# Attention and FFN part: w2's accumulation interleaved unit by unit with w1's, the w2 tiles and the projections in separate PSUM tiles, the subtraction of whole turns moved from GpSimd to VectorE

### Which function is being tuned?

```python
x = layernorm(x + mamba(x) @ W_out + b_out)      # selective scan, inner width 1024, y @ W_out is the out-projection
x = layernorm(x + softmax(where(mask == 0, -1e9, (x @ wq.T + bq) @ k.T / sqrt(32))) @ v @ wo.T + bo)   # 16 heads, 77 keys
hidden = x @ W1 + b1                             # width 2048
q = hidden + (cos(theta) * w_re + sin(theta) * w_im) * w_im * sin(theta + 0.1 * hidden) * 0.1
x = layernorm(x + relu(q) @ W2 + b2)
```

### What does the change do?

- TensorE: a unit of w2 for both tiles (`second(b, n)`) now stands between the hidden units from unit 3 on; units 4 to 7 of the hidden width come after q and among the scores. x1's transposes come after three hidden units instead of four. The last pieces of w2 stand among the transposes of the probabilities.
- PSUM: w2 keeps `nat`; the out-projection and wo accumulate in `sps`.
- VectorE: it subtracts the whole turns itself (`fraction`), which GpSimd did. The masking is one minimum against a cap instead of a multiplication by `keep` and an addition of `fill` (`softmax_a` before). The norm after wo moves to the head of the next pass, the norm after w2 to behind the low half of x2.
- ScalarE: the two exps have one read-out of a hidden unit between them and no sine; the read-out of the attention's values is split by tile (`values_high`, `values_low` on VectorE).
- SyncE: the store of the output of chunk c-2 comes in pass c, and in the last pass that of the last chunk as well.

The diff of the instruction order and the functions that it uses, cut to its core:

```diff
-            def second(b, t, n0, n1):
-
-                for n in range(n0, n1):
-                    pe.wait_ge(s_actl, b * NU + n + 1)
-                    natural(act16, w_2, NF, t, 2 * n, 2 * n + 2, s_nat["w2"])
+            def second(b, n, tiles=range(NT)):
+
+                pe.wait_ge(s_actl, b * NU + n + 1)
+                for t in tiles:
+                    if n == 0:
+                        pe.wait_ge(s_r["w2"], b * NT)
+                    natural(nat[:, t, :], act16, w_2, NF, t, 2 * n, 2 * n + 2, s_nat["w2"])
+
+            def out_projection(c, t, k0, k1, back):
+                if k0 == 0:
+                    pe.wait_ge(s_yl, c + 1)
+                    if back:
+                        pe.wait_ge(s_r["wo"], (c - 1) * NT + t + 1)
+                natural(sps[:, t, :], y16, w_out, NJ, t, k0, k1, s_nat["outproj"])
...
-                    for n in range(4):
+                    for n in range(3):
                         hidden(b, n)
                 if front:
                     pe.wait_ge(s_x["outproj"], (c + 1) * NT)
                     pe.wait_ge(s_x2l, c)
                     transposes(x1, tr, s_x1tp)
                 if back:
-                    hidden(b, 4)
-                    hidden(b, 5)
+                    hidden(b, 3)
+                    pe.wait_ge(s_wlo, W2_SPLIT)
+                    second(b, 0)
...
                 if back:
-                    hidden(b, 6)
+                    second(b, 1)
                 if front:
                     pe.wait_ge(s_q, (c + 1) * KD)
                     scores(c, 0, batch, (0, 1))
                 if back:
+                    hidden(b, 4)
+                if front:
+                    scores(c, 0, batch, (2, 3))
+                if back:
+                    second(b, 2)
+                if front:
+                    scores(c, 1, batch, (0, 1))
+                if back:
+                    hidden(b, 5)
+                if front:
+                    scores(c, 1, batch, (2, 3))
+                if back:
+                    second(b, 3)
+                    hidden(b, 6)
+                    second(b, 4)
                     hidden(b, 7)
                 if front:
-                    scores(c, 0, batch, (2, 3))
-                if back:
-                    pe.wait_ge(s_wlo, W2_SPLIT)
-                    if front:
-                        pe.wait_ge(s_r["outproj"], (c + 1) * NT)
-                    else:
-                        pe.wait_ge(s_r["wo"], c * NT)
-                    second(b, 0, 0, 3)
-                if front:
-                    scores(c, 1, batch, (0, 1))
-                if back:
-                    second(b, 0, 3, 5)
-                if front:
-                    scores(c, 1, batch, (2, 3))
-                if back:
-                    second(b, 0, 5, 8)
-                    second(b, 1, 0, 2)
-                for t in range(NT):
-                    for half in range(2):
-                        if front:
-                            probs_t(c, t, (2 * half, 2 * half + 1))
-                        if back:
-                            second(b, 1, 2 + 2 * t + half, 3 + 2 * t + half)
-                    if front:
-                        attend(c, t, batch)
-                if back:
-                    second(b, 1, 6, 8)
-                if front:
-                    pe.wait_ge(s_avl, c + 1)
+                    probs_t(c, 0, (0, 1))
+                if back:
+                    second(b, 5)
+                if front:
+                    probs_t(c, 0, (2, 3))
+                if back:
+                    second(b, 6, (0,))
+                if front:
+                    attend(c, 0, batch)
+                    probs_t(c, 1, (0, 1))
+                if back:
+                    second(b, 6, (1,))
+                if front:
+                    probs_t(c, 1, (2, 3))
+                if back:
+                    second(b, 7, (0,))
+                if front:
+                    attend(c, 1, batch)
+                if back:
+                    second(b, 7, (1,))
+                if front:
                     for t in range(NT):
-                        if back:
-                            pe.wait_ge(s_r["w2"], b * NT + t + 1)
-                        else:
-                            pe.wait_ge(s_r["outproj"], (c + 1) * NT)
-                        natural(xa16, w_o, KD, t, 0, KD, s_nat["wo"])
+                        pe.wait_ge(s_avl, c * NT + t + 1)
+                        pe.wait_ge(s_pt, c * 8 + 8)
+                        natural(sps[:, t, :], xa16, w_o, KD, t, 0, KD, s_nat["wo"])
...
+                    deviation("wo", 1, b)
                     act.wait_ge(s_x2tp, c)
                     act.wait_ge(s_hp, b * NF)
                     nc.scalar.activation(x2_16[:, 0, :, :], tr[:, :, :], ACT.Copy).then_inc(s_x2t, 1)
-                if front:
+                    if not (isinstance(c, int) and c == 1):
+                        deviation("w2", 2, b - 1)
+                if not back:
...
                 if back:
-                    for n in range(4):
-                        hid_out(b, n)
-                        if n >= 1:
-                            sine(b, n - 1)
-                        if n >= 2:
-                            relu(b, n - 2)
+                    hid_out(b, 0)
+                    hid_out(b, 1)
+                    if front:
+                        deviation("outproj", 0, c)
+                    sine(b, 0)
+                    hid_out(b, 2)
+                    relu(b, 0)
...
-                    for n in range(4, 6):
-                        hid_out(b, n)
-                        sine(b, n - 1)
-                        relu(b, n - 2)
+                    sine(b, 1)
+                    hid_out(b, 3)
+                    relu(b, 1)
+                    sine(b, 2)
+                    sine(b, 3)
+                    relu(b, 2)
...
+                if back:
+                    hid_out(b, 4)
+                    sine(b, 4)
+                    hid_out(b, 5)
+                    relu(b, 4)
+                if front:
+                    exps(c, 0)
+                if not back:
+                    weights_high(8)
+                if back:
+                    hid_out(b, 6)
+                if front:
+                    exps(c, 1)
+                if not back:
+                    weights_high(9)
+                if back:
+                    sine(b, 5)
+                    sine(b, 6)
+                    relu(b, 5)
+                    hid_out(b, 7)
+                    relu(b, 6)
+                if front:
+                    probs_out(c, 0, (0, 1))
+                if back:
+                    sine(b, 7)
+                if front:
+                    probs_out(c, 0, (2, 3))
+                if back:
+                    relu(b, 7)
+                if not back:
+                    weights_high(10)
+                if front:
+                    values_high(c, 0)
+                    probs_out(c, 1, (0, 1, 2, 3))
+                    values_high(c, 1)
...
-                if back:
+                if back and not front:
                     deviation("w2", 2, b)
-                if front:
-                    deviation("wo", 1, c)
...
                     nc.vector.tensor_scalar(x[:, t, :], x[:, t, :], mv[:, i, t, 0:1], rstd[:, i, t:t + 1],
                                             ALU.subtract, ALU.mult).then_inc(s_x[n], 1)
 
-            def whole_turns(b, n):
+            def fraction(b, n):
 
                 dve.wait_ge(s_h, b * NU + n + 1)
                 nc.vector.tensor_scalar(whole[:, n % 2, :, :], arg[:, n % 3, :, :], ROUND, ROUND, ALU.add, ALU.subtract)\
                     .then_inc(s_wh, 1)
+                dve.wait_ge(s_wh, b * NU + n + 1)
+                nc.vector.tensor_tensor(arg[:, n % 3, :, :], arg[:, n % 3, :, :], whole[:, n % 2, :, :], ALU.subtract)\
+                    .then_inc(s_fr, 1)
...
-                                            keep[:, t:t + 1, :].broadcast_to([P, HU, CTX]), ALU.mult).then_inc(s_sc, 1)
-
-            def softmax_a(c, t):
-
-                base = (c * NT + t) * 3
+                                            cap[:, t:t + 1, :].broadcast_to([P, HU, CTX]), ALU.min).then_inc(s_sc, 1)
+
+            def row_maximum(c, t):
                 dve.wait_ge(s_sc, c * 8 + (t + 1) * LANES)
-                nc.vector.tensor_tensor(pr[:, t, :, :], pr[:, t, :, :], fill[:, t:t + 1, :].broadcast_to([P, HEADS, CTX]),
-                                        ALU.add).then_inc(s_sma, 1)
-                dve.wait_ge(s_sma, base + 1)
                 nc.vector.tensor_reduce(smax[:, t, :], pr[:, t, :, :], AXIS_X, ALU.max).then_inc(s_sma, 1)
-                dve.wait_ge(s_sma, base + 2)
+
+            def less_maximum(c, t):
+                dve.wait_ge(s_sma, c * NT * 2 + 2 * t + 1)
                 nc.vector.tensor_tensor(pr[:, t, :, :], pr[:, t, :, :],
```

(148 more changed lines are left out.)

43 lines of the change are left out of this document (16 added, 27 removed).

### What does the profiler show before the change?

The page is one execution under the profiler, slowest core; times in us unless marked ns, Lnnn a source line. Parts: engine busy times, 40 slices in busy tenths (PEclk is TensorE's granted clock), DMA queues, the critical chain, the costliest instruction groups (busy, mean ns, idle before and its releaser), DMA issues. The chain is left out here.

```text
span 3534.3 us, 49312 instructions
## 1 busy us (share of the span) xinstructions
PE 2971.4 (84%) x18868; PEld 1341.0 (38%) x18868; DVE 2813.4 (80%) x2954; ACT 1938.4 (55%) x3475; POOL 2109.9 (60%) x1117
## 2 busy tenths in 40 slices
PE   5978788788788787887888579998888888888897
PEld 2222222222222222221222155555555566655564
DVE  3999999999999999999999856666666666666664
ACT  4776666667666766676664444444444444444443
POOL 3788988888989889898897422222232233332221
PEclk8999999999999999998996579999999999999999
DMA  3111121111111111111113310000000000000000
GB/s 139 60 38 58 37 66 42 37 54 51 45 57 45 57 45 39 57 47 50 51 40 102 115 60 25 25 25 25 25 19 25 19 13 24 25 25 25 25 8 13
DMA packets 92544, 153.63 MB, mean 43 GB/s; under 512 B 12001, under 2 KB 29025, under 8 KB 91874
## 3 DMA queue, kind: packets, MB, share of 16 engines
q1 hardware_dynamic: 92386, 151.54, 13.5%
HBM read 92.79 MB, written 58.72 MB: 43 GB/s over the span
## 5 line engine op out<-in xcount | busy, mean ns | idle before, releaser
L713 POOL TENSOR_TENSOR h<-h,c_rep 128x1024 f32<-128x1024 f32 x512 | 1199.6, 2357 | 251.0 <-ACT carry L527 250.9
L643 DVE TENSOR_TENSOR_SCAN h<-r_ps,carry,h 128x512 f32<-128x512 f32 x768 | 941.7, 1269 | 27.3 <-ACT r_ps L521 27.1
L521 ACT ACTIVATE r_ps<-r_ps,decay 128x512 f32<-128x512 f32 x1024 | 632.6, 657 | 330.2 <-PE r_ps L295 329.9
L630 DVE TENSOR_TENSOR h<-u_ps,b_rep 128x1024 f32<-128x1024 f32 x512 | 617.9, 1207 | 32.1 <-PE u_ps L306 31.1
L1462 POOL TENSOR_TENSOR units<-units 128x512 f32<-128x512 f32 x128 | 162.4, 1269 | 460.1 <-DVE units L1319 460.1
L306 PE MATMUL u_ps<-dtu,spread 32*128 32x512 f16 x2048 | 334.2, 406 | 109.9 <-DVE h L630 108.8
L295 PE MATMUL r_ps<-dt,spread 32*128 32x512 f16 x2048 | 331.6, 403 | 75.9 <-DVE h L643 63.5
L318 PE MATMUL y_ps<-h,gather 128*32 128x512 f32 x2048 | 302.7, 660 | 89.8 <-POOL h L713 88.7
L643 DVE TENSOR_TENSOR_SCAN h<-r_ps,zero,h 128x512 f32<-128x512 f32 x256 | 314.0, 1270 | 12.1 <-ACT r_ps L521 12.1
L40 PE MATMUL fps<-x,region 128*128 128x256 f16 x1024 | 292.8, 286 | 24.6 <-ACT units L1140 22.2
L42 PE MATMUL fps<-x,region 128*128 128x256 f16 x1024 | 292.3, 285 | 0.0
(11 more groups left out here) (219 smaller groups left out, 6036.7 us busy)
## 6 DMA issues: line engine op xcount, KB each, us to landing
u_t_dram<-u SPq DMA_DIRECT2D x16, 1024.0 KB, 4.8
z_t_dram<-zs SPq DMA_DIRECT2D x32, 512.0 KB, 2.9
uz<-u_t_dram SPq DMA_DIRECT2D x64, 256.0 KB, 3.8
uz<-z_t_dram SPq DMA_DIRECT2D x64, 256.0 KB, 4.4
y_t_dram<-y SPq DMA_DIRECT2D x64, 256.0 KB, 2.3
y_t<-y_t_dram SPq DMA_DIRECT2D x15, 1024.0 KB, 6.1
x_in<-dram_x SPq DMA_DIRECT2D x16, 512.0 KB, 3.5
result<-x SPq DMA_DIRECT2D x16, 512.0 KB, 3.1
```

The source lines that it names most:

```text
L521: nc.scalar.activation(bank, bank, ACT.Exp, scale=decay[:, col:col + 1]).then_inc(s_da, 1)
L630: nc.vector.tensor_tensor(h[:, g % H_GROUPS, o:o + 2, :], u_ps[:, :, :], b_rep[:, c % 2:c % 2 + 1, :].broadcast_to([P, 2, TS]), ALU.mult). ...
L643: nc.vector.tensor_tensor_scan(row, r_ps[:, 2 * (pair % 2) + o, :], row, start, ALU.mult, ALU.add)\
L713: nc.gpsimd.tensor_tensor(rows, rows, c_rep[:, c % 2:c % 2 + 1, :].broadcast_to([P, 2, TS]), ALU.mult)\
```

### How fast was the old version?

| what | value |
|---|---|
| time, median of 3 runs | 3525.56 us |
| the profiled execution, its own time | 3536.19 us |
| its span | 3534.3 us |
| TensorE busy (matmuls) | 2971.4 us, 84% |
| VectorE busy | 2813.4 us, 80% |
| ScalarE busy | 1938.4 us, 55% |
| GpSimd busy | 2109.9 us, 60% |
| mean granted TensorE clock | 0.914 |

### What did the forecast say?

The prediction took TensorE to bound the second phase: 15 passes gaining 6 us each give 90 us, the last pass 6 us more, so 3525.6 - 96 is about 3430 us, between 3370 and 3505 us.

### What happened to the run time?

The kernel now needs 1.6% less time.

| | before | after |
|---|---|---|
| time, median | 3525.49 us (3525.31 to 3526.0) | 3470.07 us (3465.34 to 3473.87) |
| ratio to before | 1 | 0.9842, 95% interval 0.9825 to 0.9859 |
| the profiled execution's span | 3534.3 us | 3472.1 us |
| mean granted clock of TensorE | 0.914 | 0.928 |

The change made the kernel 55 us faster (1.6%). The spans differ by 62.2 us, because the profiled execution of before took 10.7 us more than its median, and that of after 3.8 us more. To place the gain, take ScalarE's read-out of x2's transposes, which starts once in each of the 15 passes that have a front and a back. These are its lines in the view of one source line (durations in ns, then first and last start in us), before first, then after.

The account below looks back on a forecast made before the run.

Parts of the forecast that it names:

- The scores of tile 1 wait 4.8 us for VectorE, because the subtraction of the maximum takes 4.44 us beside GpSimd: Second phase, each pass: TensorE loses 4.8 us before tile 1's scores; the long wait is VectorE's 4.44 us subtraction beside GpSimd.
- The low clock behind that wait costs 3 us a pass: After the scores' wait the granted clock is 0.50 for at least 6 us, costing TensorE 3 us more a pass.
- Hidden and w2 units between the scores take the waits away: Second phase: units placed between the scores give TensorE some 10 us of work where it waited.
- VectorE takes on 8 subtractions, 5 us a pass, loses two additions of the mask, and has idle time for that: VectorE's load: 8 subtractions add an estimated 5 us a pass, two mask additions go, and its idle time suffices.
- New waits of 2 us at unit 0 and 3 us at unit 5: w2: unit 0 waits 2 us behind x1's norm, unit 5 3 us behind both softmaxes, partly given back by the clock.
- 6 us a pass are kept: Of 9.7 us lost a pass about 6 are gained net, over 15 passes 90 us.
- 6 us more in the last pass: Last, shorter pass: w2 fills the waits between hidden units instead of following them, gaining 6 us.

### Why the prediction held in direction and range, and missed in size

In what follows a pass is the part of the loop that works on the front of one chunk and the FFN of the chunk before it; there are 15. The FFN's hidden width and its second product w2 go in eight units, and a unit of w2 can start when VectorE has made that unit's mix and low half. A filler is matmuls that nobody reads.

The change is three changes, and single runs take it apart:

| order of the work | subtraction of whole turns | masking of before | masking as one minimum |
|---|---|---|---|
| before | GpSimd | 3525.5 us | 3432.1 us |
| new | GpSimd | 3475.9 us | 3423.5 us |
| new | VectorE | 3522.3 us | 3470.1 us (the change) |

**The main cause of the 55 us is the masking as one minimum.** With it taken back alone the changed kernel took 3522.3 us, 0.9986 of before; put into the kernel before alone it gave 3432.1 us, more than the whole change. The new order gained 50 us with the old masking, but only 9 us with the new one, and moving the subtraction to VectorE cost 46 to 47 us with either. So with the old masking those two cancel (3522.3 us against 3525.5 us).

In the traces, averaged over 14 passes, a pass has 9.4 us of TensorE waiting and 5.8 us of its work lost to the low clock before, 10.0 and 1.8 us with the change, 10.8 and 4.0 us with the change but the old masking, and 6.5 and 1.8 us with the minimum alone in the kernel before. In the old order the minimum took away mostly one wait and the low clock behind it; in the new one it gave 0.8 us of waiting and 2.2 us of clock, and that clock is in part that behind unit 0 of w2, whose wait of 3.0 us did not change. Why it stays up there with the minimum is not shown.

The prediction of 3430 us, with a range of 3370 to 3505 us, forecast 96 us of gain where 55 came. That the direction held is in part luck: it forecast the gain from the new order, which the move to VectorE used up, and the part that brought the 55 us it counted only as relief for an engine with time to spare.

- *The scores of tile 1 wait 4.8 us for VectorE, because the subtraction of the maximum takes 4.44 us beside GpSimd.* Right for 3.0 of the 4.8 us. With GpSimd's low half of y cut to an eighth the subtraction took 1.44 us, the wait 1.8 us and the kernel 3463.8 us.
- *The low clock behind that wait costs 3 us a pass.* Right in kind, too small. Windows of 3 us show 6.0 us of TensorE work lost to the clock in one pass before, 4.3 of it behind this wait and 1.7 behind a smaller one, and 1.7 us after the change. With a filler in that wait the kernel before took 3484.0 us.
- *Hidden and w2 units between the scores take the waits away.* Right: all four of TensorE's waits of before are gone, though new ones came. But the long one did not need the new order. Leaving out the 1.4 us addition of the mask slid VectorE's subtraction out from under GpSimd's 4.06 us operation, so that it took 1.44 us, and the 4.8 us wait became 0.3 us in the old order.
- *VectorE takes on 8 subtractions, 5 us a pass, loses two additions of the mask, and has idle time for that.* **This is the step that failed.** It treated both as load, when both stand in the chain in front of a wait. The two mask additions were worth 52 us in the new order and 92 us in the old. The subtractions cost 47 us: ahead of the mixes that unit 5 of w2 waits for, VectorE spent 2.29 us beside GpSimd on finding unit 6's whole turns and 0.69 us on subtracting them. With the subtraction back on GpSimd it needed 0.43 us there, and the wait of unit 5 fell from 6.4 to 2.9 us.
- *New waits of 2 us at unit 0 and 3 us at unit 5.* Right in place. Unit 0 waited 3.0 us and unit 5 6.4 us, since its four mixes took 5.66 us beside GpSimd, against 1.67 us without it. The 1.93 us that the prediction put for a mix in front of unit 0 is its time beside a GpSimd operation of 1.27 us; in the changed kernel the same two instructions take 0.87 us there, but one of the subtractions takes 2.73 us beside GpSimd. With GpSimd given almost nothing to do in front of unit 5 the four mixes took 1.87 us, the wait was 1.1 us, and the kernel took 3371.2 us.
- *6 us a pass are kept.* 3.1 us were (91.73 to 88.59 us). TensorE waits slightly longer than before, 9.9 against 9.3 us a pass, and all the gain of a pass is work that runs at the higher clock.
- *6 us more in the last pass.* About right: 8.1 us between the spans, 6.7 us with the order alone (58.6 against 65.3 us).

Left open, beside the clock behind unit 0: the parts of the new order (the placing of w2, the norms moved into the next pass, the separate PSUM tiles) were not tried one by one, nor was VectorE's subtraction in the old order.

### What carries over to other kernels?

Cost an instruction by what waits for the end of its chain, not by its engine's idle share: leaving out two additions of 1.4 us gave 6.3 us a pass in the kernel before, and 5 us estimated as harmless took 3.3 in the changed one. Look on the timeline for what runs on GpSimd at the same moment, since a small shift of one engine decides which instruction takes three times as long or more, and whether anyone waits for it. When a change bundles an order, a move between engines and a cheaper formula, try each alone: the best kernel measured here with all of the reference's work is the change without its move to VectorE, at 3423.5 us.

### What did the runs show of the hardware?

- VectorE and GpSimd hold each other up. Four mixes took 1.67 us alone and 5.66 us beside GpSimd, a subtraction of 128 x 1232 elements 1.44 and 4.44 us, a `tensor_scalar` of 128 x 512 elements 0.42 and 2.29 us. The Trainium skill, "GPSIMD Engine Reference", section "Key points", says that GpSimd shares its SBUF interfaces with VectorE, with contention for VectorE instructions in a 2-port mode or with two SBUF inputs. The trace agrees for the first two, which read two SBUF tensors; that the third runs in a 2-port mode is nothing that a run here shows. The lengths look like one operation waiting for the other's end, not like a shared rate: the subtraction of 4.44 us started 3.14 us before GpSimd's operation ended, and 3.14 + 1.44 = 4.58 us; with the minimum in the kernel before, a low half of 3.79 us started 3.23 us before that end, and 3.23 + 0.68 = 3.91 us, while GpSimd's operation, which started 0.88 us before the end of VectorE's subtraction, took 4.81 instead of 4.06 us. Within those 4.81 us the masking, which has one operand in PSUM, took 0.86 us, against 0.85 us with GpSimd idle.
- The granted clock drops to 0.50, the 1.2 GHz level, behind waits, but the length of one wait does not decide it. The same 3.0 us wait of w2's unit 0 was followed by a clock of 1.00 in all 14 passes of the changed kernel, by windows at 0.78 and 0.65 when a later wait had been filled with useless matmuls, and by windows at 0.64 and 0.79 with the masking of before (in all 14 passes of each). In the kernel before with GpSimd's low half of y cut to an eighth the clock fell behind a wait of 1.8 us as well (0.53). So removing one wait can go with a low clock behind another: the filler gained 41 us in the kernel before and nothing in the changed one. What decides between them is not shown.
- TensorE can get more time from useless work than from none: 40 matmuls of 256 columns in each of 15 passes made the kernel before 1.2% faster.
